# Layer 1's expert weights take their norm factors in the routed tile's copy instead of in place

### What does this kernel compute?

```python
def _ffn(xn, rw, W1, W2):
    ms = jnp.mean(xn * xn, axis=-1, keepdims=True)
    h = xn * jax.lax.rsqrt(ms + RMS_EPS) * rw
    return jax.nn.silu(h @ W1) @ W2
...
routed = jax.vmap(lambda rw_, W1_, W2_: _ffn(xf, rw_, W1_, W2_))(rms_w, w1, w2)
routed_out = jnp.einsum('end,ne->nd', routed, masked)
shared = jax.vmap(lambda rw_, W1_, W2_: _ffn(xf, rw_, W1_, W2_))(rms_w_s, w1_s, w2_s).sum(0)
return (routed_out + shared).reshape(B, T, D)
```

### Which lines change?

The copy of the first weights becomes, in layer 1, a multiplication by the norm factors, one operation for each of the two halves; the table's second row, until now used in layer 0 alone, holds where an expert's factors lie. Only the two dense units are still scaled in place, and that is placed in front of layer 0's dense block 2. The waits for the loads of the 14 expert units stand at the start of layer 1's routed part, on VectorE and on TensorE.

```diff
--- before.py
+++ after.py
@@ -236,7 +236,8 @@
         dense_junk = r("ln_g")
         router = [cl("gate_w").rearrange("p (k e) -> p k e", k=KC),
                   cl("router_w").rearrange("p (k e) -> p k e", k=KC)]
-        rms = cl("rms").rearrange("p (s k) -> p s k", k=KC)
+        rms_flat = cl("rms")
+        rms = rms_flat.rearrange("p (s k) -> p s k", k=KC)
 
         def cut(at, n):
             return ring[:, at:at + n], at + n
@@ -1035,7 +1036,8 @@
                 ch.then(V.tensor_reduce(which, at_or_before, AX.X, ALU.add))
                 ch.then(V.tensor_scalar(which, which, float(E - 1), None, ALU.min))
                 ch.then(V.tensor_scalar(table[:, 0, 0:NQ], which, float(UNIT), float(EXPERT_SLOT[l] * UNIT), ALU.mult, ALU.add))
-                ch.then(V.tensor_scalar(table[:, 1, 0:NQ], which, float(HC), None, ALU.mult))
+                step_of, base = ((HC, 0), (KC, EXPERT_SLOT[1] * KC))[l]
+                ch.then(V.tensor_scalar(table[:, 1, 0:NQ], which, float(step_of), float(base), ALU.mult, ALU.add))
                 assert ch.k == ROUTE_STEPS[l], ch.k
 
             def norms(v, half, at, loaded, value):
@@ -1138,6 +1140,9 @@
                 if l == 0:
                     dve.wait_ge(s_eb, 32)
                     dve.wait_ge(s_units0, 96)
+                else:
+                    for u in range(EXPERT_SLOT[1], SLOTS):
+                        dve.wait_ge(s_unit1[u], 16)
 
                 def step(st):
 
@@ -1145,7 +1150,14 @@
                         s, t = st.slot(W1_LAG), st.tile(W1_LAG)
                         at = dve.value_load(table[0:1, 0, bass.ds(t, 1)], min_val=EXPERT_SLOT[l] * UNIT, max_val=top_at)
                         after(dve, y.h, st, W1_LAG, 2)
-                        V.tensor_copy(q_w1[:, s, :], flat[:, bass.ds(at, W2_AT)]).then_inc(y.w1, 1)
+                        if l == 0:
+                            V.tensor_copy(q_w1[:, s, :], flat[:, bass.ds(at, W2_AT)]).then_inc(y.w1, 1)
+                        else:
+                            at_rms = dve.value_load(table[0:1, 1, bass.ds(t, 1)], min_val=EXPERT_SLOT[1] * KC,
+                                                    max_val=(EXPERT_SLOT[1] + EXPERTS[1] - 1) * KC)
+                            for k in range(KC):
+                                V.tensor_scalar(q_w1[:, s, k * HID:(k + 1) * HID], flat[:, bass.ds(at + k * HID, HID)],
+                                                rms_flat[:, bass.ds(at_rms + k, 1)], None, ALU.mult).then_inc(y.w1, 1)
                     if l == 0 and st.has(HID_LAG):
                         s, t = st.slot(HID_LAG), st.tile(HID_LAG)
                         at = dve.value_load(table[0:1, 1, bass.ds(t, 1)], min_val=0, max_val=(EXPERTS[0] - 1) * HC)
@@ -1252,11 +1264,11 @@
             routed(0)
             rotation()
             masked_weights()
-            dense(0, range(DENSE_BEFORE[0], NBLK), [UNITS1_EARLY[0:2], UNITS1_EARLY[2:5], UNITS1_EARLY[5:8]])
+            dense(0, range(DENSE_BEFORE[0], NBLK), [(), UNITS1_EARLY[0:2], ()])
             entry(1)
             queues(1, route(1))
             dense_begun(1)
-            dense(1, range(DENSE_BEFORE[1]), [(8, 9) + UNITS1_LATE[0:2], UNITS1_LATE[2:]])
+            dense(1, range(DENSE_BEFORE[1]), [(), ()])
             routed(1)
             for i in range(DENSE_BEFORE[1], NBLK - 1):
                 dense(1, [i], [()])
@@ -1456,7 +1468,7 @@
                     if st.has(HID_LAG):
                         s, t = st.slot(HID_LAG), st.tile(HID_LAG)
                         pe.wait_ge(y.qtc, t + 1)
-                        pe.wait_ge(y.w1, t + 1)
+                        pe.wait_ge(y.w1, (t + 1) * (1, KC)[l])
 
                         after(pe, y.hb if l == 0 else y.ha, st, HID_LAG, 2)
                         for c in range(HC):
@@ -1484,7 +1496,8 @@
                 if l == 0:
                     pe.wait_ge(s_units0, 96)
                 else:
-                    pe.wait_ge(s_rms, SLOTS * KC)
+                    for u in range(EXPERT_SLOT[1], SLOTS):
+                        pe.wait_ge(s_unit1[u], 16)
                 pipeline(pe, TILES[l], STORE_LAG, step)
                 pe.wait_ge(y.oc, TILES[l])
```

### What did one profiled run look like?

The page is one execution under the profiler, slowest core; times in us unless marked ns, Lnnn a source line. Parts: engine busy times, 40 slices in busy tenths (PEclk is TensorE's granted clock), DMA queues, the critical chain, the costliest instruction groups (busy, mean ns, idle before and its releaser), DMA issues.

```text
span 712.3 us, 12771 instructions
## 1 busy us (share of the span) xinstructions
PE 677.7 (95%) x3719; PEld 551.6 (77%) x3720; DVE 337.6 (47%) x874; ACT 168.5 (24%) x379; POOL 177.3 (25%) x239
## 2 busy tenths in 40 slices
PE   7989999799999999989989988999999999999997
PEld 6764798699999995557578845578999999997656
DVE  6776783365444444044467656204344344441063
ACT  1445122222222220311316651201111111111120
POOL 0750673050000004750003314750000000001770
PEclk9999999999999999999999999999999999999999
DMA  9999742632222214895020073221222222221361
GB/s 327 395 377 288 236 145 74 220 113 74 74 69 65 73 59 114 260 379 215 0 81 39 2 295 107 100 104 52 74 72 66 68 74 70 69 66 54 108 182 49
DMA packets 60573, 94.14 MB, mean 132 GB/s; under 512 B 9728, under 2 KB 51584, under 8 KB 57216
## 3 DMA queue, kind: packets, MB, share of 16 engines
q1 hardware_dynamic: 54400, 77.00, 31.2%
q0 software_dynamic: 6144, 16.79, 7.4%
HBM read 59.68 MB, written 34.08 MB: 132 GB/s over the span
## 4 chain that ended last, share of the span: by engine, by line
PE 79%; DVE 6%; POOL 4%; issue 3%; DMA 3%; SPq 2%; ACT 2%; DVEq 0%; ACTq 0%; POOLq 0%
PE ps L1464 21%; PE ps L1480 20%; PE ps L1522 11%; PE ps L1510 10%; PE ps L1392 6%; PE ps L1276 5%; POOL queue L638 4%; PE ps L1341 3%; SPq L540 2%; PE ps L1369 2%; DMA units<-in_units 1%; PE ps L1320 1%; DVE small L1045 1%; DVE ring L921 1%; DVE z_all L889 1%
## 5 line engine op out<-in xcount | busy, mean ns | idle before, releaser
L1464 PEld LDWEIGHTS ps<-ring 128*128 128x128 f32 x1312 | 160.4, 193 | 7.6 <-issue 2.0
L1464 PE MATMUL ps<-ring 128*128 128x128 f32 x1312 | 161.4, 277 | 2.9 <-DVE ring L1148 2.8
L1480 PE MATMUL ps<-units,ring 128*128 x656 | 155.4, 380 | 1.1 <-issue 0.6
L1480 PEld LDWEIGHTS ps<-units,ring 128*128 128x128 f32 x656 | 118.3, 190 | 14.9 <-issue 2.1
L1522 PE MATMUL ps<-units,ring 128*128 128x256 f32 x512 | 113.9, 383 | 6.6 <-issue 3.7
L1522 PEld LDWEIGHTS ps<-units,ring 128*128 128x128 f32 x512 | 98.2, 192 | 24.8 <-issue 8.1
L1510 PE MATMUL ps<-znt,units 128*128 (+1 forms) x256 | 111.9, 594 | 2.7 <-DVE units L1133 1.0
L663 POOL DMA_INDIRECT z_all<-answer,pos_i x32 | 31.1, 973 | 305.1 <-DMA answer<-ring 295.9
L1510 PEld LDWEIGHTS ps<-znt,units 128*128 128x128 f32 x256 | 48.1, 190 | 61.1 <-issue 59.8
L1148 DVE COPY ring<-units 128x1024 f32 x82 | 60.5, 739 | 46.3 <-issue 46.1
L638 POOL DMA_INDIRECT queue<-z_all,pos_i x64 | 64.2, 1004 | 58.4 <-DVE table L1038 39.5
(11 more groups left out here) (158 smaller groups left out, 602.3 us busy)
## 6 DMA issues: line engine op xcount, KB each, us to landing
units<-in_units SPq DMA_DIRECT2D x24, 1024.0 KB, 11.0
z_all<-queue SPq DMA_DIRECT2D x82, 128.0 KB, 2.0
answer<-ring SPq DMA_DIRECT2D x82, 128.0 KB, 1.7
queue<-units SPq DMA_DIRECT2D x1, 5760.0 KB, 27.9
queue<-ring SPq DMA_DIRECT2D x1, 4736.0 KB, 32.3
units<-in_x_cols SPq DMA_DIRECT2D x4, 512.0 KB, 9.1
res<-in_x_rows SPq DMA_DIRECT2D x4, 512.0 KB, 9.9
units<-in_w1c SPq DMA_DIRECT2D x4, 512.0 KB, 5.3
```

The source lines that it names most:

```text
L1464: i = mm(ps[2 + s][:, c * P:(c + 1) * P], q_w1[:, s, k * HID + c * P:k * HID + (c + 1) * P], q_col[:, s, k, :], start=(k == 0), stop=(k == ...
L1480: i = mm(ps[6 + s][:, 0:D], q_hidc[:, s, c, :], flat[:, bass.ds(at + W2_AT + c * D, D)], start=(c == 0), stop=(c == HC - 1))
```

### How long did it take before?

| what | before |
| --- | --- |
| time, median of 3 runs | 718.37 us (718.32 to 720.04) |
| profiled execution: its own time | 714.11 us |
| profiled execution: its span | 712.3 us |
| TensorE (PE) busy | 677.7 us, 95% |
| VectorE (DVE) busy | 337.6 us, 47% |
| PE busy in 303 to 307 us | 1.01 us, granted clock 1.00 |
| PE granted clock in 482 to 486 us | 0.63 |
| a routed tile of layer 1 after the next, on PE (493.53 to 497.26 us) | 3.73 us |

### What did the forecast say?

TensorE was taken to bound the kernel nearly everywhere, so only its idle stretches could give time back. The terms -3.0, -0.6, +0.45, +0.4 and 0 us were summed to -2.8 us, 715.6 us, range 713.6 to 718.4 us.

### Did it help?

Faster: a run takes 0.67% less time than it did.

| what | before | changed |
| --- | --- | --- |
| median time | 718.32 us (7 runs) | 711.34 us (7 runs, 710.14 to 715.57) |
| ratio to before, 95% interval | 1 | 0.9933 (0.9912 to 0.9954) |
| the same pair timed again later | 715.40 us (23 runs) | 711.16 us (12 runs), ratio 0.9951 (0.9929 to 0.9973) |
| profiled execution: own time, span | 714.11 us, 712.3 us | 712.83 us, 711.0 us |
| VectorE busy in that execution | 337.6 us | 329.4 us |

The change makes the kernel faster by 0.67%, or 0.49% in the second comparison: 4.8 and 3.5 us of 718 and 715 us. The two profiled executions differ by only 1.3 us. Where the work went can be read from the two traces; how large the gain is, only from the timed executions.

What follows compares the result with a forecast made beforehand.

Steps and rivals of the forecast that it cites:

- first term: Layer 0's dense block 1: TensorE's 2.99 us idle for the load of units 0 and 1 goes, -3.0 us.
- The scatters: Hand-over to layer 1's routed tiles: four scatters no longer slowed, about 1.1 us in all, of which -0.6 us counted.
- The new copy: Layer 1's first routed tile: two operations of about 0.41 us replace one of 0.69 us, plus a table read: +0.45 us.
- second table read: First routed tile: an added lookup of about 0.3 us, counted within the +0.45 us.
- The fourteen waits at the start of the stage: Start of layer 1's routed part, on two engines: +0.4 us, an estimate.
- No cost in the loop: Routed-tile loop: the same 0.45 us fits in VectorE's slack and TensorE asks for the weights a step later: 0.
- The way to the other side: Every routed tile: VectorE's longer step delays TensorE, 0.1 us in 45 tiles, +4.5 us, giving 720.1 us; no separate chance.

### Why was the prediction right in its mechanism and too small?

The kernel became 4.8 us faster (3.5 us when timed again). The main cause is the wait in layer 0's dense block 1 that the change removes. VectorE scaled units 0 and 1 ahead of the additions that empty the product banks, and had to wait for their load. TensorE stood idle for 2.3 to 3.0 us there in each of three profiles with that order (a fourth had constants multiplied in that time), and not at all in each of four without it. With the order alone changed and all scaling left in place, the kernel took 708.53 us against 716.06 us. With the new copy and the old order it took 717.87 us. The traces show the size of it: from the first of block 1's 64 products into the banks that VectorE empties to layer 1's first dense product, TensorE took 117.76 to 117.77 us in each of the four profiles without the wait, and 121.02, 121.94 and 122.03 us in the three with it (121.32 us in the one with constants). The two ends of that stretch, in the first profile of before and of changed:

```profile
296.60 7.07 PE L1522 MATMUL ps<-units,ring 128*128 128x256 f32 x32
306.66 7.17 PE L1522 MATMUL ps<-units,ring 128*128 128x256 f32 x32 [2.99 <-DVE units L1211]
...
417.62 7.04 PE L1510 MATMUL ps<-znt,units 128*128 128x512 f32 x16
```

```profile
296.46 13.98 PE L1535 MATMUL ps<-units,ring 128*128 128x256 f32 x64
...
414.22 8.73 PE L1523 MATMUL ps<-znt,units 128*128 128x512 f32 x16
```

So the wait cost 3.3, 4.2 and 4.3 us. In the profiles in which no low clock delayed the routing, TensorE took 65.19 and 65.20 us from layer 1's first dense product to its first routed product with the new copy, and 64.70 and 64.73 us with the plain copy and the scaling in place. So about 0.5 us is lost there: the faster scatters less the slower hand-over to the routed tiles, both below. Together that is an estimate of 2.8 to 3.8 us of gain, against the 3.5 and 4.8 us measured.

- **The prediction's first term, -3.0 us for that wait, had the right cause, and was mis-sized.** This is the step that failed: it priced the wait by its idle time in one profile, and put nothing for the time that TensorE loses at a low clock behind it. In the two other profiles with the wait, the 32 products behind it took 8.82 and 8.86 us instead of 7.07 us, at a granted clock of 0.66 to 0.67. With the idle 2.26 and 2.31 us that makes 4.0 and 4.1 us. The profile that the prediction had was the one of three without this, so its 3.0 us fitted that execution (3.3 us over the stretch above) and not the other two. The Trainium skill, "TensorE: Matmul & The Clock Gate", section "HAM oscillation — how this bites in real kernels", says that a long enough wait between bursts of products puts TensorE back to its lower clock, so that the next burst starts slowly and that loss comes on top of the wait. The traces agree in two profiles of three (1.75 and 1.79 us lost behind the wait) and not in the third (0.1 us), and there it was the longest of the three waits, 2.99 us, that was followed by the full clock.
- **The timed executions point the same way, loosely.** For each of them the mean granted clock is known. Before: 62 executions, mean 715.97 us, mean clock 0.9897. Changed: 19 executions, mean 711.72 us, mean clock 0.9919. A stretch at half clock that costs 1.75 us lasts twice that and lowers the mean of 716 us by 0.0024, so 0.001 of mean clock is worth about 0.7 us; a line through the 62 executions gives 0.5 us. The difference of 0.0022 in clock then answers for 1.1 to 1.6 us of the 4.3 us, an estimate, and 2.7 to 3.1 us are left, close to the idle time. The mean does not say where the clock was low, though, and not every low stretch costs time: in the first 20 us of the first profiles of both kernels it was 0.91, which lowers the mean by 0.0025 by itself, and block 1 was reached no later (those products start at 296.60 and 296.46 us) than in the three profiles with 1.00 there (296.87 to 297.16 us). That the removed wait is what raised the clock is argued, not shown: with the wait kept and TensorE busy in it, the time was 714.71 us against 715.40 us, a difference inside its interval.
- **The scatters were predicted 1.1 us faster as VectorE stopped scaling beside them, of which 0.6 us would count.** They were 0.9 us faster: 40.4 us from first to last against 41.3 us. The first of them takes 1.12 us even without scaling beside it, which the prediction had put at 0.96 us. About 0.5 us reached TensorE where nothing else was in the way: its wait ahead of the first routed tile's transposes was 0.52 us instead of 1.02 to 1.05 us. In the first profile of the changed kernel it was less plain, since a low clock in 414 to 419 us had delayed the routing by 1 us and with it the scatters. The Trainium skill, "Trainium Architecture — The Big Picture", section "What this means for kernel authors", says that VectorE and GpSimd contend for a shared port pair and that it is an exclusive lock. The trace fits: 1.21 us for a scatter while VectorE scales and 0.97 us while it does not; which resource it is, no run here shows.
- **The new copy was priced at +0.45 us once, in layer 1's first routed tile, and costs 0.84 to 0.87 us there.** From VectorE's copy of the first transposed rows to TensorE's first routed product it is 2.46 and 2.47 us with the new copy, and 1.60 to 1.62 us with the plain one. A second table read was put at 0.3 us. But the idle time ahead of the copy grew by 0.68 us, from 0.34 to 1.02 us. The chain of waits shows where it goes, as steps of VectorE's queue: 0.30 and 0.19 us at the new read (L1156) and 0.10 us at the next line, where the two operations' addresses are set.

```profile
477.85 0.19 DVEq L1151
...
478.14 0.30 DVEq L1156
478.48 0.19 DVEq L1156
478.76 0.10 DVEq L1159
...
478.92 0.15 DVE ring L1159
```

- **The fourteen waits at the start of the stage, +0.4 us as an estimate, were not seen.** TensorE idled 0.52 us ahead of the first routed tile's transposes in three profiles with these waits, in which the scattered rows were there in time; that is what it idles in the kernel before ahead of a dense block (0.52 us at 451.44 us), with no such waits. In the four profiles without the fourteen waits it was never under 1.02 us, since the rows came later.
- **No cost in the loop was right.** The copy step is longer by 0.87 us (0.68 and 0.19), more than the 0.45 us assumed and more than VectorE's idle 0.57 us ahead of the next operation; yet TensorE's period stayed at 3.73 us. The program has TensorE ask for those weights a step later, which explains it. The way to the other side, 0.1 us in each of 45 tiles, did not come.
- **The time fell below the range also because of where it started.** The range, 713.6 to 718.4 us, was laid around a sum that starts at the first median of 718.37 us; 62 later executions of the same kernel have a mean of 715.97 us. The ratio measured puts the change at -4.8 us (-6.3 to -3.3 us), and -3.5 us when repeated, while the two medians differ by 7.0 us. The predicted -2.8 us lies just outside the first interval and inside the second (-5.1 to -1.9 us).

### What carries over to other kernels?

In an engine's program, put work that waits for a load behind the work that another engine is waiting for: moving the scaling of the units back by one block gave all of this gain, and taking 7 us of work off a half-idle engine gave none. Price an idle stretch of TensorE by its idle time and by how fast it runs behind it, and look at more than one execution before taking the clock of one profile for typical. An operation that looks its operand up in a table pays for the lookup mostly where a stage starts, since in a running pipeline the slack swallows it.

### What did the runs show of the hardware?

- Executions of one kernel on one core differ by up to 9 us of 716 us (712.89 to 721.76 us in one comparison), and part of that goes with the mean granted clock of TensorE: over 62 executions of before the correlation of time and clock is -0.73.
- Low-clock stretches move between executions. In one profile the kernel before had them at 435 us and 482 us, in the other at 307 us, 420 us and 485 us. A wait of 2.99 us was followed by the full clock, and one of 2.26 us was not. Behind the hand-over to layer 1's routed tiles such a stretch is dear: from the first routed product to the dense block behind the routed tiles TensorE took 168.4 and 169.0 us in the two profiles with the full clock there, and 170.1 to 171.9 us in the six others.
- A second scalar read from a table in front of a VectorE operation, its address used by two operations, makes the idle time ahead of it 1.02 us instead of 0.34 us. Two operations of 512 columns scaled by a per-partition factor take 0.88 us together; the plain copy of 1024 columns takes 0.69 us.
- An indirect scatter on GpSimd takes 0.96 us, and 1.20 to 1.22 us while VectorE scales in place beside it (three of them in the first profile of before); the first of the series takes 1.35 us with scaling and 1.12 us without.
